# Filtered adjacency layer: the cut at zero moved to GpSimd, part of the row count moved from TensorE to ScalarE, a quarter of the loads moved to SyncE

## The diff under test

Odd chunks are cut by GpSimd, in one instruction that takes a minimum with the largest finite number and a maximum with zero, and then squared by ScalarE; even chunks are cut and squared by VectorE in one instruction. The cut of an odd chunk waits for the square of the even chunk of its slot, and GpSimd's program runs it ahead of the loads of the slot two later. Slots whose number modulo 8 is 2, 5 or 7 (22 of the 60) are not folded: ScalarE counts their two chunks in place, after the transposes have read them, by two sign activations with a sum. SyncE issues 4 of the 16 loads of every slot but the first three, and GpSimd the other 12. The order of VectorE's and ScalarE's programs follows from that, and the final bound takes the new counts in by one more small product. In the last group VectorE takes the squares as before, and GpSimd cuts the chunks that ScalarE squares.

```diff
@@ -50,6 +50,12 @@
     RELU_AT, TURN_AT, FINISH_AT = CHUNKS // 4 + 1, CHUNKS // 2, 3 * CHUNKS // 4
     X_STEPS = N // GROUP
     COUNTS = (GROUPS - 1) * WIDES
+    by_fold = [not (n % 8 in (2, 5, 7)) for n in range(COUNTS)]
+    fold_index = [by_fold[:n].count(True) for n in range(COUNTS + 1)]
+    BY_ACT = 2 * (COUNTS - fold_index[COUNTS])
+    PER_TWO = 2 * by_fold[:2 * WIDES].count(False)
+    PAIRS = (GROUPS - 1) // 2
+    assert BY_ACT > PAIRS * PER_TWO
...
@@ -172,12 +182,34 @@
         e_f = t_tiles[:, 0:2, :].rearrange("p s n -> p (s n)")[:, 0:N]
 
 
+        def wait_slot(engine, n):
+            done = n - A_RING + 1
+            if done <= COUNTS and by_fold[done - 1]:
+                engine.wait_ge(folded, fold_index[done])
+            elif done <= COUNTS:
+                engine.wait_ge(s_counted, 2 * (done - fold_index[done]))
+            else:
+                engine.wait_ge(a_counted, 4 * (done - COUNTS))
+            engine.wait_ge(turned, 2 * done)
+
+        def wait_landed(engine, n):
+            later = n // A_RING
+            engine.wait_ge(a_loaded[n % A_RING], 256 + 64 * (4 - SYNC_ROWS) * later)
+            if later:
+                engine.wait_ge(a_half_loaded[n % A_RING], 64 * SYNC_ROWS * later)
+
+        def slot_pieces(n, rows):
+            g, w = divmod(n, WIDES)
+            strips = adj[(GROUPS - 1 - g) * GROUP:(GROUPS - g) * GROUP, :].rearrange("(i c) n -> c i n", c=32)
+            return [(a_tiles[32 * q + j:32 * q + 32:4, n % A_RING, :, :],
+                     strips[j::4, :, w * WIDE + q * RUN:w * WIDE + (q + 1) * RUN]) for j in rows for q in (0, 2, 1, 3)]
+
         def a_chunk(k):
 
             low = k % 2 * QUARTER
             return a_tiles[:, k // 2 % A_RING, :, low:low + QUARTER]
 
-        on_vector = [k % ON_VECTOR == 0 or k < HEAD or LAST <= k < ALL - 1 and k % 4 != 3 for k in range(ALL)]
+        on_vector = [k % 2 == 0 or k == 1 if k < LAST else k < ALL - 1 and k % 4 != 3 for k in range(ALL)]
 
         def squares_of_kind(k):
 
...
@@ -269,11 +299,8 @@
                 sp.dma_start(dst, src).then_inc(consts_loaded, 16)
 
             sp.wait_ge(pre_ready, X_STEPS)
-            for g in range(GROUPS):
-                if g == GROUPS - 1:
-                    sp.wait_ge(used, T_RING + ALL - 3)
-                    for dst, src in ((same_row_sb, same_row), (same_fold_sb, same_fold)):
-                        sp.dma_start(dst, src).then_inc(same_loaded, 16)
+
+            def rows_in_and_out(g):
                 if g >= 1:
                     sp.wait_ge(y_ready, g + 2)
                 sp.dma_start(x_sb[:, :].rearrange("p (t d) -> p t d", t=TILES), x_rows[GROUPS - 1 - g])\
@@ -282,6 +309,18 @@
                     sp.wait_ge(o_ready, g)
                     sp.dma_start(out_rows[GROUPS - g], o_sb[:, :].rearrange("p (t d) -> p t d", t=TILES))\
                         .then_inc(o_stored, 16)
+
+            for n in range(A_RING, ALL_WIDE):
+                wait_slot(sp, n)
+                for dst, src in slot_pieces(n, range(4 - SYNC_ROWS, 4)):
+                    sp.dma_start(dst, src).then_inc(a_half_loaded[n % A_RING], 16)
+                g, w = divmod(n, WIDES)
+                if w == WIDES // 2 and g >= 1:
+                    rows_in_and_out(g - 1)
+            sp.wait_ge(used, T_RING + ALL - 3)
+            for dst, src in ((same_row_sb, same_row), (same_fold_sb, same_fold)):
+                sp.dma_start(dst, src).then_inc(same_loaded, 16)
+            rows_in_and_out(GROUPS - 1)
             for half in range(2):
                 sp.wait_ge(o_ready, GROUPS + half)
                 tiles = slice(2 * half, 2 * half + 2)
...
@@ -335,11 +374,8 @@
 
             def square(k):
                 a = a_chunk(k)
-                dve.wait_ge(a_loaded[k // 2 % A_RING], 256 * (k // 2 // A_RING + 1))
-                if on_vector[k]:
-                    V.scalar_tensor_tensor(a, a, 0.0, a, ALU.max, ALU.mult).then_inc(squared_v, 1)
-                else:
-                    V.tensor_scalar(a, a, 0.0, None, ALU.max).then_inc(cut_ready, 1)
+                wait_landed(dve, k // 2)
+                V.scalar_tensor_tensor(a, a, 0.0, a, ALU.max, ALU.mult).then_inc(squared_v, 1)
 
             def turn(k):
                 wait_squared(dve, k)
@@ -350,17 +386,24 @@
                             a_chunk(k).rearrange("p i (b r) -> p i b r", r=32)).then_inc(turned, 1)
 
             V.memset(t_tiles[:, T_RING - 1, 0:GROUP // 2], 0.0).then_inc(warm_set, 1)
+            V.memset(f_count[:, :], 0.0).then_inc(counts_clear, 1)
             dve.sem_inc(y_ready, 2)
             for k in range(ALL):
                 g, c = divmod(k, CHUNKS)
-                square(k)
-                if k < HEAD - 1:
+                if on_vector[k]:
+                    square(k)
+                if k < 2:
                     turn(k)
-                    if k == 0:
-                        dve.wait_ge(consts_loaded, 32)
-                        V.tensor_copy(fold_bf[:, :], fold_sb[:, :]).then_inc(fold_ready, 1)
-                elif k >= HEAD:
+                if k == 0:
+                    dve.wait_ge(consts_loaded, 32)
+                    V.tensor_copy(fold_bf[:, :], fold_sb[:, :]).then_inc(fold_ready, 1)
+                if k >= LAST:
                     turn(k - 1)
+                elif k == 2:
+                    turn(2)
+                elif k % 2 == 0 and k >= 4:
+                    turn(k - 1)
+                    turn(k)
                 if c == FINISH_AT and 1 <= g < GROUPS - 1:
                     finish(g - 1)
             turn(ALL - 1)
...
@@ -436,10 +490,16 @@
                     S.activation(junk[:, 0:strips.stop - strips.start, :], a_chunk(k)[:, strips, :], ACT.Sign,
                                  accum_out=a_count[:, c, part:part + 1]).then_inc(a_counted, 1)
 
+            def count_turned(k):
+
+                at = 2 * (k // 2 - fold_index[k // 2]) + k % 2
+                act.wait_ge(turned, k + 1)
+                S.activation(a_chunk(k), a_chunk(k), ACT.Sign, accum_out=s_count[:, at:at + 1]).then_inc(s_counted, 1)
+
             def count_folded(n):
 
-                act.wait_ge(folded, n + 1)
-                sums = work[:, n % 4, :]
+                act.wait_ge(folded, fold_index[n] + 1)
+                sums = work[:, fold_index[n] % 4, :]
                 S.activation(sums, sums, ACT.Sign, accum_out=f_count[:, n:n + 1]).then_inc(f_counted, 1)
 
             def filter(k):
...
@@ -483,16 +543,28 @@
             for m in range(G_EARLY, X_STEPS):
                 copy_g(m)
             act.wait_ge(consts_loaded, 32)
+            act.wait_ge(counts_clear, 1)
 
             for k in range(ALL):
                 g, c = divmod(k, CHUNKS)
-                if not on_vector[k]:
+                if LAST <= k:
+                    if not on_vector[k]:
+                        square(k)
+                    if k < ALL - 1:
+                        count_last_group(k)
+                    if k == LAST + 1 and not by_fold[COUNTS - 1]:
+                        count_turned(LAST - 1)
+                    filter(k - 1)
+                elif k % 2 == 1 and k >= 3:
+                    if k > 3:
+                        filter(k - 2)
+                    if not by_fold[k // 2 - 1]:
+                        count_turned(k - 2)
                     square(k)
-                if LAST <= k < ALL - 1:
-                    count_last_group(k)
-                if k >= HEAD:
                     filter(k - 1)
-                if k % 2 == 1 and 3 <= k <= LAST + 1:
+                    if not by_fold[k // 2]:
+                        count_turned(k - 1)
+                if k % 2 == 1 and 3 <= k <= LAST + 1 and by_fold[(k - 3) // 2]:
                     count_folded((k - 3) // 2)
                 if c == RELU_AT and g >= 1:
                     relu(g - 1)
...
@@ -572,11 +644,11 @@
 
                 wait_squared(pe, 2 * n)
                 wait_squared(pe, 2 * n + 1)
-                pe.wait_ge(f_counted, n + 1)
+                pe.wait_ge(f_counted, fold_index[n] + 1)
                 upper = a_tiles[:, n % A_RING, :, :].bitcast(BF16).rearrange("p i (n two) -> p i n two", two=2)
                 for i in range(STRIPS):
                     w = i % 4
-                    ins = T.matmul(work[32 * w:32 * w + 32, n % 4, :], fold_bf[:, :], upper[:, i, :, 1],
+                    ins = T.matmul(work[32 * w:32 * w + 32, fold_index[n] % 4, :], fold_bf[:, :], upper[:, i, :, 1],
                                    start=(i < 4), stop=(i >= STRIPS - 4))
                 ins.then_inc(folded, 1)
 
@@ -640,7 +712,7 @@
                 make_g(m)
             for k in range(ALL):
                 g, c = divmod(k, CHUNKS)
-                if k % 2 == 1 and 1 < k < LAST:
+                if k % 2 == 1 and 1 < k < LAST and by_fold[k // 2]:
                     fold_slot(k // 2)
                 if 2 <= k < CHUNKS:
                     multiply(k - 1)
...
@@ -705,30 +781,25 @@
```

(87 more changed lines are left out.)

## The computation

```python
def _L0_gnn_ref(h, adj, simlar, W_proj, b_proj, W_gcn, b_gcn):
    T = 350
    sim = jnp.tanh(adj * simlar)
    filt = sim * (adj > 0).astype(sim.dtype)
    vals, idx = jax.lax.top_k(filt, T)
    nnz = jnp.sum(filt != 0, axis=1)
    keep = jnp.arange(T)[None, :] < nnz[:, None]
    rows = jnp.arange(filt.shape[0])[:, None]
    new_adj = jnp.zeros_like(filt).at[rows, idx].set(jnp.where(keep, vals, 0.0))
    h2 = jnp.tanh(h @ W_proj + b_proj)
    return jax.nn.relu(new_adj @ (h2 @ W_gcn) + b_gcn)

# x: 8192 x 128, adj: 8192 x 8192, float32, mostly zeros; simlar is adj
x = _layernorm(x + _L0_gnn_ref(x, adj, adj, W_proj, b_proj, W_gcn, b_gcn))
```

## The kernel as it stood

| | before |
|---|---|
| time, median of 3 runs (lowest to highest) | 1019.89 us (1019.32 to 1020.26) |
| the profiled execution: time, span | 1020.3 us, 1018.5 us |
| busy: TensorE / its weight loads | 1003.3 us (99%) / 465.4 us (46%) |
| busy: VectorE / ScalarE / GpSimd | 930.3 us (91%) / 926.8 us (91%) / 807.7 us (79%) |
| mean granted clock of TensorE | 0.995 |
| the chain that ended last: TensorE's share | 89%, of it 77% the products and 6% the folds |
| bytes moved, mean rate | 282.59 MB, 277 GB/s |

### Its profile

How to read it: one execution, slowest core, us unless ns; L and a number is a source line. 1 busy time by engine, 2 the same in 40 slices (tenths; PEclk the granted TensorE clock), 3 DMA queues, 4 the chain that set the end, 5 groups by cost and what they waited for, 6 DMA issues and landing times.

```text
span 1018.5 us, 9362 instructions
## 1 busy us (share of the span) xinstructions
PE 1003.3 (99%) x3439; PEld 465.4 (46%) x3439; DVE 930.3 (91%) x467; ACT 926.8 (91%) x451; POOL 807.7 (79%) x1076
## 2 busy tenths in 40 slices
PE   8999999999999999999999999999999999999996
PEld 5543444444444444444444444444444444444785
DVE  0899999999999989999998999999899998989994
ACT  6789999989898998989999898998989899899994
POOL 6497989888998978888887897888798798879401
PEclk9999999999999999999999999999999999999998
DMA  9988998889799888979888897988889898898701
GB/s 314 348 291 270 312 310 276 303 279 315 255 319 306 284 280 288 316 243 315 292 285 281 281 313 252 318 290 277 296 268 310 277 296 282 284 315 264 255 6 33
DMA packets 167728, 282.59 MB, mean 277 GB/s; under 512 B 83072, under 2 KB 100096, under 8 KB 167680
## 3 DMA queue, kind: packets, MB, share of 16 engines
q0 software_dynamic: 147456, 269.03, 79.2%
q1 hardware_dynamic: 19648, 12.73, 4.1%
q10 hardware_dynamic: 576, 0.20, 0.1%
HBM read 277.17 MB, written 4.19 MB: 276 GB/s over the span
## 4 chain that ended last, share of the span: by engine, by line
PE 89%; ACT 4%; DVE 3%; issue 3%; DMA 1%; SPq 0%; POOL 0%; POOLq 0%; DVEq 0%
PE acc L594 77%; PE work L579 6%; ACT t_tiles L448 2%; ACT junk L436 1%; DVE a_tiles L340 1%; PE work L566 1%; PE acc L544 1%; ACT a_tiles L427 1%; DVE t_tiles L349 1%; DMA g_sb<-in_x 1%; PE acc L618 1%; PE work L618 1%; PE acc L633 1%; PE work L557 1%; PE acc L604 0%
## 5 line engine op out<-in xcount | busy, mean ns | idle before, releaser
L724 POOL DMA_DIRECT2D a_tiles<-in_adj x1024 | 748.3, 739 | 156.6 <-PE work L579 91.8
L594 PE MATMUL acc<-t_tiles,g_sb 128*128 128x512 f32 x1920 | 842.1, 596 | 2.8 <-ACT t_tiles L448 2.8
L349 DVE STREAM_TRANSPOSE t_tiles<-a_tiles 128x4096 f32<-128x4096 f32 x128 | 568.1, 4438 | 31.1 <-ACT a_tiles L427 30.2
L594 PEld LDWEIGHTS acc<-t_tiles,g_sb 128*128 128x128 f32 x1920 | 360.3, 190 | 460.9 <-issue 455.6
L448 ACT ACTIVATE t_tiles<-t_tiles 128x4096 f32<-128x4096 f32 x128 | 461.8, 3608 | 60.5 <-DVE t_tiles L349 60.5
L427 ACT ACTIVATE a_tiles<-a_tiles 128x4096 f32<-128x4096 f32 x105 | 378.6, 3605 | 0.0
L342 DVE TENSOR_SCALAR a_tiles<-a_tiles 128x4096 f32<-128x4096 f32 x105 | 237.2, 2259 | 1.5 <-DMA a_tiles<-in_adj 1.5
L340 DVE SCALAR_TENSOR_TENSOR a_tiles<-a_tiles 128x4096 f32<-128x4096 f32 x23 | 100.9, 4385 | 27.8 <-DMA a_tiles<-in_adj 27.8
L579 PE MATMUL work<-a_tiles,fold_bf 128*32 128x512 bf16 x960 | 65.4, 391 | 1.3 <-issue 1.3
L702 POOL TENSOR_TENSOR o_sb<-y_sb,mean 128x512 f32<-128x512 f32 x15 | 27.1, 1804 | 37.3 <-DVE var_eps L334 37.0
L579 PEld LDWEIGHTS work<-a_tiles,fold_bf 128*32 128x32 bf16 x960 | 19.8, 94 | 53.0 <-issue 37.8
(11 more groups left out here) (65 smaller groups left out, 180.8 us busy)
## 6 DMA issues: line engine op xcount, KB each, us to landing
a_tiles<-in_adj POOLq DMA_DIRECT2D x1024, 256.0 KB, 4.8
x_sb<-in_x SPq DMA_DIRECT2D x16, 256.0 KB, 2.8
out_dram<-o_sb SPq DMA_DIRECT2D x15, 256.0 KB, 3.4
g_sb<-in_x SPq DMA_DIRECT2D x3, 1024.0 KB, 10.5
g_sb<-in_x SPq DMA_DIRECT2D x4, 256.0 KB, 4.3
out_dram<-o_sb SPq DMA_DIRECT2D x2, 128.0 KB, 2.7
eye_sb<-in_eye ACTq DMA_DIRECT2D x1, 64.0 KB, 3.3
junk<-in_L_gnn_W_proj ACTq DMA_DIRECT2D x1, 64.0 KB, 3.7
```

The source lines that it names most:

```text
L349: V.transpose(t_tiles[:, k % T_RING, :].rearrange("p (b i r) -> p i b r", i=STRIPS, r=32), a_chunk(k).rearrange("p i (b r) -> p i b r", r= ...
L594: ins = T.matmul(acc[:, g % 2, :], g_sb[:, c, b, :], t_tiles[:, k % T_RING, b * GROUP:(b + 1) * GROUP], start=(c == 0 and b == 0), stop=(c ...
L724: pool.dma_start(a_tiles[32 * q + j:32 * q + 32:4, n % A_RING, :, :], strips[j::4, :, at:at + RUN]).then_inc(a_loaded[n % A_RING], 16)
```

## On the chip

The kernel now needs 22.3% more time.

The changed kernel takes 1245.4 us (median of 4 runs, 1242.8 to 1254.2) against 1019.6 us; the ratio is 1.223, 95% interval 1.217 to 1.229. It is 226 us slower.

The account below looks back on a forecast made before the run. The prediction took TensorE, 99% busy, to bound the kernel: 1019.9 us less 22.4 us for 22 folds plus 4 us for late slots, about 1001 us. Its range was 992 to 1035 us.

Parts of the forecast that it names:

- TensorE bounds the kernel, and a fold that goes saves 1.02 us: TensorE's steady slots: 14.00 us of matmuls plus a 1.02 us fold; 22 folds gone save 22.4 us.
- the other engines can follow: Per slot, against a period of about 14.6 us: ScalarE about 14.3 us, VectorE about 13.9, GpSimd 14.2.
- late slots: Over the whole span: some 4 us lost, as three engines stand within 5% of the new period.
- A counted slot takes ScalarE 18 us, bridged by the ring of four tiles: ScalarE in three slots of eight: two counts, 7.2 us, make a slot 18 us; only the four-tile ring bridges it.
- the issue time saved on GpSimd: GpSimd's loads: it issues 12 a slot at 0.75 us each, 9.0 us.
- The cut on GpSimd: GpSimd's 128x4096 cut: estimated at 4.2 us, half of 8.3 us because it has one input instead of two.
- opposite case: GpSimd's cut takes 8.3 us, so GpSimd needs 18.3 us a slot and bounds; about 1210 us; slower overall given 0.25.

## Review

### Why the prediction was wrong

The main cause of the 226 us: a buffer of the ring of three goes round more slowly. It is loaded later, by the loads that SyncE issues, and freed later, by the counts on ScalarE. The round, from a slot's first load to the next first load into the same buffer, went from 45.0 to 56.2 us, so a slot from 15.0 to 18.7 us. With SyncE's loads given back to GpSimd alone the kernel took 1097.2 us, with 14 of the 22 counted slots given back to the fold alone 1135.6 us, and with both 1021.5 us, level with the 1019.6 us of before. On top of 1021.5 us SyncE's loads alone cost 114 us and the 14 counted slots alone 76, and together they cost 224, 34 us more than their sum.

- "TensorE bounds the kernel, and a fold that goes saves 1.02 us": the first half is right for the kernel before, where nothing stood between a fold and the products. The saving no run shows: with 8 folds left out, and all loads on GpSimd, TensorE's busy time fell from 1003.3 to 996.6 us, but the kernel took 1021.5 us. What failed in the changed kernel is the condition behind it, that the other engines can follow.
- The step that failed is the test of that condition. The prediction added up each engine's busy time for a slot, found every sum under the new period of 14.6 us, and put late slots at 4 us in the whole span. Against the 997.2 us that 22 folds fewer would leave (1019.6 - 22.4) the kernel took 248 us more, not 4. The sums were sound: VectorE's square 4.41 us and transpose 4.42, ScalarE's 3.60 for each pass, GpSimd's 11.8 us at most. But a slot's steps (load, square, transpose, tanh, count, next load) follow one another, and the prediction had no term for that chain. Before, a slot lay loaded for 3.8 us on average until VectorE began on it; that was the reserve. SyncE's loads put the landing back by more than that, and the next load into a buffer started 8.0 us after the second transpose of a counted slot instead of 0.1 us after that of a folded one. In the changed kernel a slot lay loaded for 0.9 us, and VectorE waited 261.9 us for loads between 100 and 1170 us.
- A delay is also passed on from slot to slot, which the prediction did not look at: in both kernels VectorE's program works on a slot's first chunk before it turns the second chunk of the slot before. In one stall of the changed kernel VectorE stood from 609.8 to 620.4 us for a load, while that second chunk, squared by 610.2 us, was turned only from 624.75 us, behind the late slot's square; so its buffer too was freed late. Turning it first was not tried.
- "A counted slot takes ScalarE 18 us, bridged by the ring of four tiles": the wrong ring. The tiles behind the transposes can bridge it; the slots ahead of them can't. Where all loads came from GpSimd, a buffer's next load was issued 32.3 us after its landing with three of eight slots counted, and 28.4 us after it with one of eight.
- The prediction had no term at all for moving 4 of 16 loads to SyncE but the issue time saved on GpSimd. Put into the kernel before by itself this move took 1094.9 us, 75 us more. With it the last GpSimd load of a slot landed 22.8 to 24.3 us after the slot's first issue; with all loads on GpSimd it was 16.6 to 17.7 us. SyncE's own loads were in before that; it was GpSimd's that came late. Each of SyncE's loads reports 8 completions where GpSimd's reports 16, and the DMA engines run at half share at the end of a burst: that fits loads on half of the engines. Given 16 partitions and 16 completions, such loads took 19.0 us of engine time instead of 14.0 and the kernel 1258.1 us. Coming from SyncE alone in that form, they kept the DMA engines busy nearly all the time at 251 GB/s, where GpSimd's loads move 344 GB/s in windows of full share.
- The Trainium skill, "DMA: Bandwidth & Descriptors", section "Rules for kernel authors", says that spreading loads over issuing engines brings no bandwidth and saves issue time only. The traces agree and go further: in windows of full share the rate fell from 344 to 306 GB/s, and it was 347 again with SyncE's loads given back.
- The cut on GpSimd was put at 4.2 us and measured 3.60. The prediction's opposite case, a cut of 8.3 us that makes GpSimd the bound and the kernel 1210 us, came near the measured time by a mechanism that wasn't there, so that is luck. With the cut left on GpSimd and the other two parts taken back the kernel took 1021.5 us.

Not settled: how much of SyncE's share is the uneven spread over engines and how much the slower loads; whether the counts cost because they hold a buffer or because ScalarE's next square stands behind them; and why the rest of the change gains nothing, though in the run with 1021.5 us 8 folds fewer (8 x 1.02 = 8 us) stood on TensorE.

### What to carry to other kernels

Before adding up busy time, follow one buffer round its ring: from the first issue to landing, to the last reader, to the next issue. The sum is always the number of buffers times the period; the reserve is in the waits, above all in how long a buffer lies loaded before its first reader. Here that was 3.8 us, and loads that landed 5.1 us later cost 75 us by themselves, with no engine over 94% busy. Look in each engine's program, too, for work on an older buffer that stands behind a wait for a newer one. And a load moved to another issuing engine is another load: look at packets per load, landing and rate at full share before counting the issue time as saved.

### What the runs showed of the hardware

- GpSimd's min and max of 128x4096 float32 in one instruction takes 3.60 us, well under the 8.3 us that eight times its product of two 512-element inputs (1.04 us) would be. The Trainium skill, "GPSIMD Engine Reference", section "Elementwise — side-by-side cycle accounting", gives 1.03 cycles an element for bodies of at most two operations and reckons with 1.2 GHz; as an estimate from these figures of the Trainium skill 4096 elements take 3.52 us, and the trace agrees within 3%.
- A load's issue on GpSimd takes 600 to 603 ns in the five kernels without VectorE's cuts (TENSOR_SCALAR, 2.26 us), and 748 and 760 ns (100 to 950 us) in the two with them where GpSimd issues most loads, 16 or 12 a slot. The Trainium skill, "DMA: Bandwidth & Descriptors", section "SWDGE vs HWDGE vs iDMA", says that VectorE's two-port modes lock GpSimd out of the memory where it writes descriptors. These rows agree, but they show only that the two go together: no row tells the mode of VectorE's cuts, which at 2.26 us take about half of its square's 4.4 us.
- In one stall of the changed kernel TensorE's granted clock was at its lower level from 636 to 644 us, 0.50 (1.2 GHz), after TensorE had stood since 629.9 us. The fold behind that stall took 1.90 instead of 1.09 us, and the next 32 products 15.51 instead of 14.00. So this stall cost 2.3 us more than its idle time. Over the span the mean is 0.915, against 0.995 before, and the same 1920 products kept TensorE busy for 873.6 us instead of 842.1.
